# Attention's row sums by tiles of four on GpSimd, and a new order of the stage after attention

### Which function is being tuned?

```python
x = x + xattn(layernorm(x), ctx, w_q, w_kv, w_concat)       # x: (16, 64, 512), ctx: (16, 1601, 512)
#   attn_prob = softmax(q k^T / sqrt(32));  out = attn_prob @ v;  return out @ w_concat      (16 heads of 32)
x = x + mixer(layernorm(x), ...)
#   proj = x @ W_in.T -> gate (1024), value_raw (1024), params (32 heads x 2)
#   value = silu(dw_bias + sum_k xp[:, k:k+T] * dw_weight[:, k])                             (4 taps)
#   dt = clip(softplus(params_0 + dt_bias), 1e-4, 0.1);  kd = 0.5 * sigmoid(params_1)
#   bc = value @ W_bc.T, normalised;  then per time step, for every head:
#     S = 1 / (1 + dt*kd + dt*dt*A);  z = S*(z - dt*A*s + dt*Bz*u);  s = s + dt*z + dt*Bx*u;  y = Cz.z + Cx.s
#   return ((y + skip*value) * silu(gate)) @ W_out.T
x = x + ffn(layernorm(x), ...)
```

### Which lines change?

Part one: from batch 10 to 14 GpSimd adds the exponentials of key tiles 0 to 3, 4 to 7 and 8 to 11 (three additions of 128x1024 float32 for each four), and TensorE multiplies ones by these three sums and by key tile 12, where it multiplied them by all 13 tiles. The exponentials have four buffers from batch 10 on, where they had two.

Part two: all eight `cat` come ahead of `turn` 4 to 7, and all `turn` ahead of the products of the parameters; both `params` stand ahead of value 1, and ScalarE does the first Silu ahead of the logarithm of the damping product. VectorE starts the parameters' series when three of the four exponentials are there. The split of value tiles 6 and 7 goes from GpSimd to VectorE, GpSimd waits for `s_pdr` ahead of its splits, and the norms of the first group are scaled after 12 steps of the second half of the recurrence instead of 8.

```diff
 CONST_AT = (11, 10)
 VBANK = ((0, 1, 4, 5), (4, 5))
+SUM_FROM, SUM_TO = 10, 15
+QUADS = 3
 DS, AS = 4096.0, 16.0
 LOG1P = [(-1.0) ** (k + 1) / k for k in range(1, 9)]
...
         wql = carve(CH // 2, F16).rearrange("p (c n) -> p c n", c=DC)
         xah, xal = oth, otl
+        pr += [carve(2 * 512), arena[:, cursor[0] - 4 * 1024:cursor[0] - 3 * 1024]]
+        quad = [carve(2 * 512), arena[:, cursor[0] - 4 * 1024:cursor[0] - 3 * 1024]]
         cursor[0] = 0
...
             return u if g % 2 == 1 and u < 2 * SUB else None
+        def prob(k):
+
+            return pr[k % 2] if k < SUM_FROM * KT else pr[(2, 3, 0, 1)[(k - SUM_FROM * KT) % 4]]
+
+        def adds_up(b):
+
+            return SUM_FROM <= b < SUM_TO
+
+        def quads_before(b):
+
+            return QUADS * (b - SUM_FROM)
+
         def units_before(kt):
...
                 nc.gpsimd.tensor_tensor(wl[:, d, lo], st, wh[:, d, lo], ALU.subtract).then_inc(s_wlo, 1)
                 pool.wait_ge(s_wlo, q - 1)
+            for b in range(SUM_FROM, SUM_TO):
+                for i in range(QUADS):
+                    o, k = quads_before(b) + i, KT * b + 4 * i
+                    if o >= 2:
+                        m = o - 2
+                        if m % QUADS == QUADS - 1:
+                            pool.wait_ge(s_pv, KT * (SUM_FROM + m // QUADS + 1))
+                        else:
+                            pool.wait_ge(s_ones, 2 * (m // QUADS) + m % QUADS + 1)
+                    pool.wait_ge(s_exp, 2 * k + 4)
+                    nc.gpsimd.tensor_tensor(quad[o % 2], prob(k), prob(k + 1), ALU.add).then_inc(s_quad, 1)
+                    for e in (2, 3):
+                        pool.wait_ge(s_quad, 3 * o + e - 1)
+                        pool.wait_ge(s_exp, 2 * (k + e) + 2)
+                        nc.gpsimd.tensor_tensor(quad[o % 2], quad[o % 2], prob(k + e), ALU.add).then_inc(s_quad, 1)
             pool.wait_ge(s_y, 8)
             nc.gpsimd.memset(pd, 0.0).then_inc(s_pdz, 1)
...
             for k, half in enumerate((early_h, early_l)):
                 nc.gpsimd.dma_start(x16[k].rearrange("p (c t) -> p c t", c=DC), half).then_inc(s_xst, 16)
-            for v in range(VC):
+            pool.wait_ge(s_pdr, 1)
+            for v in range(VC - 2):
                 pool.wait_ge(s_vhi, v + 1)
                 wait(pool, s_vlo, v - 1)
...
                     pe.wait_ge(s_vv, b + 1)
                     wait(pe, s_pvfree, b)
-                for h, a in enumerate((vv[b % 3][0:nk, kt, :], ones[0:nk, 0:DH])):
+                def add(h, a, p, last):
                     for j in range(4):
-                        last = mm(ps[32 * j:32 * j + 32, PVB, 256 * h:256 * h + 256].rearrange("p (c t) -> p c t", c=DC), a,
-                                  pr[k % 2][0:nk, :].rearrange("p (c j t) -> p c j t", c=DC, j=4)[:, :, j, :],
-                                  start=(kt == 0 and h == 0), stop=(kt == KT - 1 and h == 1))
+                        ins = mm(ps[32 * j:32 * j + 32, PVB, 256 * h:256 * h + 256].rearrange("p (c t) -> p c t", c=DC), a,
+                                 p.rearrange("p (c j t) -> p c j t", c=DC, j=4)[:, :, j, :],
+                                 start=(kt == 0 and h == 0), stop=last)
+                    return ins
+
+                p = prob(k)[0:nk, :]
+                last = add(0, vv[b % 3][0:nk, kt, :], p, False)
+                if not adds_up(b) or kt == KT - 1:
+                    last = add(1, ones[0:nk, 0:DH], p, not adds_up(b) and kt == KT - 1)
+                if adds_up(b) and kt == KT - 1:
+                    pe.wait_ge(s_quad, 3 * quads_before(b + 1))
+                    last = add(1, ones[:, 0:DH], quad[(quads_before(b + 1) - 1) % 2], True)
                 last.then_inc(s_pv, 1)
+                if adds_up(b) and kt in (5, 9):
+                    n = quads_before(b) + (kt - 5) // 4
+                    pe.wait_ge(s_quad, 3 * (n + 1))
+                    add(1, ones[:, 0:DH], quad[n % 2], False).then_inc(s_ones, 1)
             def cat(t):
...
             for t in range(3):
                 cat(t)
-            for t in range(5):
+            for t in range(4):
                 turn(t)
                 cat(t + 3)
-            turn(5)
+            cat(7)
+            for t in range(4, 8):
+                turn(t)
             params(0)
-            turn(6)
             value(0, 0)
-            turn(7)
-            value(0, 1)
             params(1)
-            value(0, 2)
-            value(0, 3)
+            for v in range(1, 4):
+                value(0, v)
             value(0, 4)
             dt_turn()
...
                 k = KT * b + kt
                 nk = min(P, NKEY - kt * P)
-                wait(act, s_pv, k - 1)
+                if b < SUM_FROM:
+                    wait(act, s_pv, k - 1)
+                else:
+                    act.wait_ge(s_pv, k - 3)
+                    pb, pk = divmod(k - 4, KT)
+                    if adds_up(pb) and pk < KT - 1:
+                        act.wait_ge(s_quad, 3 * (quads_before(pb) + pk // 4) + max(1, pk % 4))
                 for q in range(2):
                     n = 2 * k + q
                     act.wait_ge(s_s2, n + 1)
-                    f(pr[k % 2][0:nk, 512 * q:512 * q + 512], ps[0:nk, n % 2, :], ACT.Exp, scale=SC).then_inc(s_exp, 1)
+                    f(prob(k)[0:nk, 512 * q:512 * q + 512], ps[0:nk, n % 2, :], ACT.Exp, scale=SC).then_inc(s_exp, 1)
             def attn_hi(b):
...
                 f(vh[:, v, :], val[:, v, :], ACT.Copy, scale=XS).then_inc(s_vhi, 1)
-            for t in range(5):
+            for t in range(6):
                 scale_row(t)
             for c in range(DC):
                 x_half(0, c)
-            for t in range(5, 8):
+            for t in range(6, 8):
                 scale_row(t)
+            for c in range(DC):
+                x_half(1, c)
             params(0)
             act.wait_ge(s_wlo, PIECES - 2)
             last_tap(0, 0)
-            for c in range(DC):
-                x_half(1, c)
-            last_tap(0, 1)
             params(1)
-            last_tap(0, 2)
-            last_tap(0, 3)
+            for v in range(1, 4):
+                last_tap(0, v)
+            silu(0, 0)
+            last_tap(0, 4)
             act.wait_ge(s_prod, 1)
             link(f(prod_inv, prod[:, HB:HB + HT], ACT.Ln))
...
             for m in range(4):
                 spread(0, m)
-            for v in range(VC):
+            for v in range(1, VC):
                 silu(0, v)
                 if v + 4 < VC:
...
             finish(B - 1)
             attn_lo(B - 1)
-            for t in range(5):
+            for t in range(6):
                 attn_residual(t)
                 if t:
                     attn_normal(t - 1)
+            attn_normal(5)
             for c in range(DC):
                 x_half(0, c)
-            for t in range(5, 8):
+            for t in range(6, 8):
                 attn_residual(t)
-                attn_normal(t - 1)
-            attn_normal(7)
+            for t in range(6, 8):
+                attn_normal(t)
             for c in range(DC):
                 x_half(1, c)
             def params(meanwhile):
-                dve.wait_ge(s_pe1, 4)
+                dve.wait_ge(s_pe1, 3)
                 y, r, kd = (cp[0:64, j, :] for j in (0, 2, 3))
                 dve.wait_ge(s_pdz, 1)
...
                 dt, dk = cp[0:64, 1, :], r
                 link(V.tensor_scalar(dt, r, 1e-4, 0.1, ALU.max, ALU.min))
+                dve.wait_ge(s_pe1, 4)
                 link(V.scalar_tensor_tensor(dk, kd, 0.5, dt, ALU.mult, ALU.mult))
                 V.memset(prod[:, 0:HB], 1.0)
...
             conv(0, 0)
             params(lambda: conv(0, 1))
-            for v in range(1 + 1, VC):
+            for v in range(2, VC):
                 conv(0, v)
             start(0)
-            recur(0, 0, TH)
+            dve.wait_ge(s_vlo, VC - 2)
+            split_value(0, VC - 2)
+            recur(0, 0, 2)
+            split_value(0, VC - 1)
+            recur(0, 2, TH - 2)
             dve.wait_ge(s_xst, 32)
-            recur(1, 0, TH // 4)
+            recur(1, 0, 12)
             scaled(0, 0)
-            recur(1, TH // 4, 3 * TH // 4)
+            recur(1, 12, TH - 12)
             for hf in range(2):
                 def split_gated(v):
```

More of the change, by code:

```diff
@@ L238, in build @@
         s_const, s_cdve, s_cact = sem("pool_constants"), sem("dve_constants"), sem("act_constants")
-        ln_sems = {k: [sem(f"ln{k}_{n}") for n in ("var", "std", "xn", "tr", "hi", "lo")] for k in range(2, 6)}
+        ln_sems = {k: [sem(f"ln{k}_{n}") if k != 3 or n in ("hi", "lo") else None for n in ("var", "std", "xn", "tr", "hi", "lo")]
+                   for k in range(2, 6)}
+        s_quad, s_ones = sem("probs_added"), sem("quad_used")
         s_q, s_qhi, s_qlo = sem("q_products"), sem("q_hi"), sem("q_split")
```

### Where does the old version spend its time?

The page is one execution under the profiler, slowest core; times in us unless marked ns, Lnnn a source line. Parts: engine busy times, 40 slices in busy tenths (PEclk is TensorE's granted clock), DMA queues, the critical chain, the costliest instruction groups (busy, mean ns, idle before and its releaser), DMA issues.

```text
span 1451.2 us, 27139 instructions
## 1 busy us (share of the span) xinstructions
PE 1309.1 (90%) x11474; PEld 616.4 (42%) x11474; DVE 992.6 (68%) x1642; ACT 594.5 (41%) x1088; POOL 238.8 (16%) x186
## 2 busy tenths in 40 slices
PE   4698999999999999996697899998989999999788
PEld 3243344344443443343244455544434455545343
DVE  6857677677767777456877888778636768646642
ACT  5254555555555555533513333333234232323320
POOL 5666444444420000000300000000000000000000
PEclk9799999999999999998798899998999999999989
DMA  6878565566542300002042233433214343332201
GB/s 256 310 271 292 209 227 207 197 220 218 208 180 92 121 1 2 1 1 87 30 124 84 81 121 96 124 97 107 103 58 124 110 117 111 109 100 91 91 16 43
DMA packets 52632, 182.62 MB, mean 126 GB/s; under 512 B 6496, under 2 KB 6880, under 8 KB 50464
## 3 DMA queue, kind: packets, MB, share of 16 engines
q1 hardware_dynamic: 50928, 178.58, 35.8%
q0 software_dynamic: 576, 2.10, 0.4%
q10 hardware_dynamic: 1008, 0.23, 0.1%
HBM read 148.37 MB, written 32.51 MB: 125 GB/s over the span
## 4 chain that ended last, share of the span: by engine, by line
PE 66%; DVE 23%; DMA 4%; ACT 3%; issue 2%; SPq 1%; DVEq 0%; ACTq 0%
PE ps L797 15%; PE ps L601 13%; PE ps L541 7%; PE ps L588 6%; PE ps L572 6%; PE ps L696 3%; DVE arena L1601 3%; DVE arena L1598 3%; PE ps L930 3%; PE ps L836 3%; DMA arena<-norm_rows 2%; DVE arena L1401 2%; PE ps L994 1%; DVE arena L1431 1%; PE ps L617 1%
## 5 line engine op out<-in xcount | busy, mean ns | idle before, releaser
L1431 DVE TENSOR_REDUCE arena<-ps 128x1 f32<-128x802 f32 x256 | 248.5, 989 | 142.7 <-PE ps L572 141.1
L1093 ACT ACTIVATE arena<-ps 128x512 f32<-128x512 f32 (+1 forms) x416 | 228.8, 597 | 167.0 <-PE ps L588 165.1
L797 PE MATMUL ps<-arena,wh 128*128 128x512 f16 x1024 | 250.2, 401 | 7.7 <-ACT arena L1169 5.3
L797 PEld LDWEIGHTS ps<-arena,wh 128*128 128x128 f16 x1024 | 102.5, 102 | 139.4 <-issue 29.2
L588 PE MATMUL ps<-arena 104*128 104x512 f16 (+1 forms) x416 | 158.0, 392 | 0.3 <-ACT arena L1093 0.3
L601 PE MATMUL ps<-arena 128*32 128x256 f32 (+1 forms) x1664 | 135.1, 397 | 3.9 <-DVE arena L1450 3.9
L572 PE MATMUL ps<-arena 96*128 96x401 f16 x512 | 133.6, 344 | 5.5 <-issue 2.9
L601 PE MATMUL ps<-arena,ones 128*32 128x256 f32 (+1 forms) x1664 | 130.3, 385 | 0.0
L797 PE MATMUL ps<-arena,wl 128*128 128x512 f16 x512 | 121.0, 379 | 0.0
L468 POOL TENSOR_TENSOR wl<-wst,wh 128x1024 f16<-128x1024 f32 x50 | 107.1, 2142 | 4.2
L541 PE MATMUL ps<-arena 128*64 128x400 f32 (+1 forms) x512 | 104.6, 556 | 1.9 <-DVE arena L1413 1.6
(11 more groups left out here) (242 smaller groups left out, 1667.2 us busy)
## 6 DMA issues: line engine op xcount, KB each, us to landing
arena<-in_ctx SPq DMA_DIRECT2D x16, 3202.0 KB, 12.2
wst<-in_w SPq DMA_DIRECT2D x52, 512.0 KB, 7.7
wh<-w SPq DMA_DIRECT2D x46, 512.0 KB, 3.6
wl<-w SPq DMA_DIRECT2D x46, 512.0 KB, 4.6
arena<-norm_rows SPq DMA_DIRECT2D x64, 256.0 KB, 4.7
w<-wh SPq DMA_DIRECT2D x48, 256.0 KB, 4.6
w<-wl SPq DMA_DIRECT2D x48, 256.0 KB, 5.3
norm_rows<-arena SPq DMA_DIRECT2D x16, 256.0 KB, 2.0
```

Source lines behind the costliest of these rows:

```text
L797: last = mm(bank(j), a[:, c, j % 2, :], b[:, c, :], start=(k == 0), stop=(k == 3 * VC - 1))
L1093: f(pr[k % 2][0:nk, 512 * q:512 * q + 512], ps[0:nk, n % 2, :], ACT.Exp, scale=SC).then_inc(s_exp, 1)
L1431: V.tensor_reduce(mxp[:, n // 2, n % 2:n % 2 + 1], ps[:, o:o + 2, 0:KB], AX.XY, ALU.max).then_inc(s_itemfree, 1)
```

### How fast was the old version?

| | |
|---|---|
| time, median of 3 runs | 1445.59 us (1444.7 to 1450.34) |
| profiled execution: own time, span | 1454.55 us, 1451.2 us |
| TensorE busy | 1309.1 us (90%) |
| VectorE busy | 992.6 us (68%) |
| ScalarE busy | 594.5 us (41%) |
| GpSimd busy | 238.8 us (16%) |
| chain that ended last | PE 66%, DVE 23%, DMA 4%, ACT 3% |
| mean granted clock of TensorE | 0.933 of full |

### What did the forecast say?

The prediction took TensorE to set attention's pace, gaining 22 us less 5 us for GpSimd and VectorE, 17 us, plus 12 us on the path between attention and groups: 29 us, to 1416.5 us, range 1406 to 1431 us.

### What happened to the run time?

New time over old: 0.9882, so faster.

The changed kernel takes 1431.4 us (median of 4 runs, 1427.15 to 1435.29), the kernel before beside it 1447.14 us (4 runs, 1444.7 to 1450.34). The ratio is 0.9882 with an interval of 0.9854 to 0.991: 1.2% faster, 13 to 21 us by the interval (1.1% by the medians). The profiled execution of after took 1427.15 us (span 1425.4 us, mean granted clock 0.934), that of before 1454.55 us.

A forecast was written before the change was run, and what follows sets the result against it.

The forecast's parts named there:

- TensorE bounds attention, and dropping 45 tiles of ones products takes 22 us off it: Attention: TensorE is always busy; five batches drop 9 of 13 ones products each, 45 x 0.5 = 22 us.
- 5 us off for GpSimd and VectorE: Attention: GpSimd's additions (19 us a batch) may hold TensorE 1 to 2 us a batch; 17 us gained remain.
- GpSimd had done the same shape next to a busy VectorE: Attention: the reason given for holding unlikely that GpSimd's additions take twice their estimated 2.14 us each.
- 12 us from the new order between attention and groups: Between attention and groups: second parameters' products 9 us earlier, VectorE's series and last splits 11 us; 12 us, all on the path.
- The strongest way to end slower: Attention: additions take twice their estimate, over 38 us a batch, TensorE waits for every sum: 1474 us, held unlikely.

### Why was the prediction right in direction and nearly twice too high in its sum?

**What the measured 1.2% is made of.** The kernel went from 1447.1 to 1431.4 us. Two halves add up: the new order between attention and the groups (alone: 1439.5 us, ratio 0.9936), worth 8.5 to 10.5 us in the traces, and the softmax sums by fours in batches 10 to 14 (alone: 1440.1 us, ratio 0.9962), worth about 7 us. The second is so small because TensorE has 17.8 us less work in the five batches but waits 10.6 us more, most of that for VectorE, whose operations GpSimd's additions lengthen. The forecast was 1416.5 us with 1406 to 1431, reckoned from the 1445.6 us measured then. The measured median lies 0.4 us beyond the upper end; 1445.6 times the measured ratio is 1428.5 us, which lies inside. The gain of 15.7 us is a little over half of the 29 forecast.

**TensorE bounds attention, and dropping 45 tiles of ones products takes 22 us off it: right in kind, too large.** TensorE's busy time in the five batches fell by 19.5 us, of which 1.7 us is a dip of the clock in the trace of before (batch 10 was busy 33.95 us at 0.95, against 32.26 at 1.00 in another run of the same work); that leaves 17.8 us. The chain's 1.00 us for 16 records, halved, was 0.5 us for a tile; a key tile with one unit of maxima scores went from 1.88 to 1.46 us, which is 0.42 us, and 45 of those are 19 us.

**5 us off for GpSimd and VectorE: this is the step that failed.** In the traces the five batches take 8.6 us less (150.3 us instead of 158.9), or about 7 without the dip, where 17 were forecast. TensorE now waits 12.6 us in them instead of 2.0: 10.6 us where 5 were put. Two things take it:

- GpSimd's additions. With buffers of constants in place of the sums, the five batches take 142.7 us instead of 150.3. In batches 10 to 13, at full clock in both traces and cut at the transpose of VectorE's maxima, for which TensorE waits, each batch is 0.98 us longer with them, 3.9 us in the four. Behind the last of these transposes come 3.6 us more: the late last sum makes 1.3 of them, a longer wait for VectorE's product behind the reciprocal, at the start of batch 14, makes 0.7 (2.34 us instead of 1.67), and about 1.5 is busy time of TensorE at a clock of 0.94 instead of 1.00, of which no run shows that the additions cause it. With the additions made but not used, and all products of ones kept, three batches take 100.1 us instead of 96.8, 1.1 us each. So this cost comes whatever TensorE does.
- VectorE's own work in the shorter batch. Without the additions TensorE still waits 6.8 us in the five batches, 3.4 of them for VectorE's maxima.

The prediction asked how long an addition takes and whether the sum comes in time. An addition is 2.38 us, not the 2.14 of the estimate, and the sum was late in one batch of five, by 1.3 us. It set VectorE's 25.4 us, which are of a stretch of 35 us, against a batch of 30; a batch of before has 24.0 us of it and one of after 26.6, in 30.5. What it left out is what GpSimd does to VectorE: that GpSimd had done the same shape next to a busy VectorE was taken for a sign of no harm. The trace of before had the harm in it, in the batches in which GpSimd splits the weights:

```profile
129.37 2.14 POOL L468 TENSOR_TENSOR wl<-wst,wh 128x1024 f16<-128x1024 f32 x1
129.46 2.27 DVE L1418 COPY arena<-arena 32x801 f16<-32x801 f16 x1
```

A copy of 0.37 us took 2.27 there. From batch 10 on GpSimd was idle, and such a copy took 0.37 us each time. VectorE's lines in the three batches 11 to 13 of before:

```profile
L1418 DVE COPY arena<-arena 32x801 f16<-32x801 f16 (+1 forms) x6 | 2.2, 367 | 0.2
...
L1407 DVE SCALAR_TENSOR_TENSOR arena<-arena 128x256 f16<-128x256 f32 x3 | 1.2, 416 | 0.0
```

and the same operations and batches in after:

```profile
L1484 DVE TENSOR_REDUCE arena<-ps 128x1 f32<-128x802 f32 x49 | 47.1, 986 | 10.8 <-PE ps L606 10.2
...
L1471 DVE COPY arena<-arena 32x801 f16<-32x801 f16 (+1 forms) x6 | 5.5, 908 | 0.2
L1460 DVE SCALAR_TENSOR_TENSOR arena<-arena 128x256 f16<-128x256 f32 x3 | 4.7, 1559 | 0.0
```

The maxima, which read PSUM, keep their 0.99 us. The copy from SBUF to SBUF goes from 0.37 to 0.91 us in the mean, and the operation with two inputs in SBUF from 0.42 to 1.56. Of these lengthenings one reaches TensorE in batches 10 to 13, that of the second copy of a batch, from 0.37 to 1.34 us. One batch of after, GpSimd, VectorE and TensorE in order:

```profile
522.59 2.36 POOL L498 TENSOR_TENSOR arena<-arena 128x1024 f32<-128x1024 f32 x1 [1.04 <-ACT arena L1145]
```

```profile
523.84 1.34 DVE L1471 COPY arena<-arena 32x800 f16<-32x800 f16 x1
...
525.21 1.89 DVE L1484 TENSOR_REDUCE arena<-ps 128x1 f32<-128x802 f32 x2
527.13 0.17 DVE L1488 TENSOR_REDUCE arena<-arena 128x8 f32<-128x16 f32 x1
...
527.45 0.27 PE L613 MATMUL ps<-ident,arena 128*8 128x128 f32 x1 [1.74 <-DVE arena L1488]
```

The copy's record ends at 525.18, 0.2 us after GpSimd's addition (524.95); the last two maxima, the row maximum and the transpose follow without a gap. 1.34 less 0.37 is 0.97 us. From one transpose to the start of this copy it is 27.2 us in the change (523.84 less 496.64) and as much without the additions (522.76 less 495.57), and from its start to the next transpose 3.61 us in the change and 2.64 without them. Batches 10, 11 and 13 show the same. So in these four batches the whole delay arises in this copy, and neither the other lengthened operations nor ScalarE's waits for buffers add to it. With this copy given to ScalarE, TensorE's waits at the transpose fell from 7.3 to 1.9 us, and the first two batches became 0.9 us shorter each; but the five together took 150.1 us, as in the change, for GpSimd's sums and ScalarE's exponentials then held TensorE, and the clock was 0.88 in the last. So the copy is the first of several limits that lie close together, and taking it away alone gains next to nothing. Moving the two-input operation, which is lengthened most, left the transpose's wait at 7.4 us: VectorE had caught up by then.

The Trainium skill, "SBUF — State Buffer", section "Who interferes with whom", states a rule that fits. A VectorE instruction with two SBUF inputs contends with a GpSimd instruction that reads SBUF. A VectorE instruction in a mode that takes both ports contends with GpSimd too, and there the second to come is blocked for the whole instruction of the first. `tensor_reduce` never contends on this chip. The trace agrees, at 0.42 to 1.56 us, 0.37 to 1.34 us and an unchanged 0.99 us; in which mode the copy ran it does not show.

**12 us from the new order between attention and groups: right in kind, and 8.5 to 10.5 measured.** The second parameters' products were to begin 9 us earlier, and begin 6.4 us earlier, counted from the end of attention. The last two turns still wait 1.5 us for VectorE, which has two residuals and two normalisations to do ahead of them. VectorE's series, forecast 11 us earlier, begins 8.4 us earlier (39.4 us after the last reciprocal instead of 47.7), and TensorE's turn of dt, which waits for the series, 7.4 us earlier: the early Silu costs two table loads of 1.28 us ahead of the inverse that VectorE needs, and it waits 0.89 us for it. The prediction let them fall where VectorE works, that is free; with the Silu put back the stretch is 79.9 instead of 80.7 us. From the first group's products to the end of the first 64 steps another 2 us come in, as 20 steps are left behind the scaled norms instead of 24 (12.9 us instead of 15.6, less 0.6 us that the norms take longer). With the order alone the gain at that point is 11.0 us (123.4 instead of 134.4), and the whole kernel is 6.6 us faster by the medians, 5.6 to 12.9 us by the interval. In the two traces the rest behind that point takes as long as before (690.0 and 690.2 us), so the groups do not give the gain back there; that the medians show less than 11.0 us lies within the interval. About 7 us from attention and 8.5 to 10.5 us from here make 15.5 to 17.5 us, beside the 15.7 measured for the whole.

**The strongest way to end slower: not met.** Sums that hold TensorE each time at twice the duration were priced at 1474 us. An addition took 11% more than estimated, and the harm came by another way.

### What carries over to other kernels?

Work given to an idle engine is not free if it lengthens the operations of another, as GpSimd's additions did with VectorE's from SBUF to SBUF. List the operations of that kind, and look at the last one before a wait on the critical path, not at busy shares: about 6 us of slack in a batch of 33 did not keep 1 us of delay from TensorE. The trace of before can show the effect already, wherever the two engines happened to work side by side. To find which of several lengthened operations counts, cut the trace at the wait itself and compare the stretches ahead of and behind each operation with a run without the cause.

When the limiting engine has its work cut by 3.6 us in a batch of 32, expect an engine that was busy for 75% of it to take part of that back; here 5 of 17.8 us went that way even without the additions. A table change that seems to fall into idle time is on the path if a later step of the same engine is waited for, here by 0.9 us.

### What did the runs show of the hardware that was not expected?

- A 32x800 fp16 copy of VectorE took 1.34 us instead of 0.37 when it came during a GpSimd addition, and ended 0.2 us after it, in each of batches 10 to 13, while the 49 maxima from PSUM in batches 11 to 13 were unchanged at 0.99 us.
- GpSimd's 128x1024 float32 addition took 2.38 us on average, its subtraction with fp16 output 2.14 us. In batch 14 of after, two additions took 5.19 us together, and a conversion of VectorE from SBUF to SBUF beside the second took 2.76 us, where the same one without the additions takes 0.68.
- The making of constants (VectorE operations of 0.2 to 2.0 us), put ahead of the splits of the queries, in batches 4 to 8, made batches 4 to 9 longer by 23 us (237.6 instead of 214.4): the waits of TensorE for those splits grew by 11 us, and the granted clock fell from 0.95 to 1.00 down to 0.87 to 0.95. No run here separates the two.
